# Cross attention of a decoder layer: four rows in flight, probabilities in fp16 halves transposed by DMA

## The edit

The stage of cross-attention is rewritten; the two others are not touched. Instead of a loop over pairs, all periods (-2 to 17) are written out one after another, and each handles four rows: `n` (two ahead), `cur`, `p` (one behind) and `q` (two behind). Four PSUM banks hold the scores of one tile; the other four are handed round among nine uses in a fixed order.

- Scores: 8 matmuls per tile, each on 32 array rows and 154 columns (one pair of heads), in place of 4 on 128 array rows and 308 columns.
- Softmax: VectorE takes the maximum and shifts, ScalarE takes the exponential into a layout of ten blocks of 128 (eight for 64 context tokens of two heads each, two for the last 13 tokens of eight heads each) and copies the upper fp16 half; GpSimd subtracts to get the lower half. No sum and no division of the probabilities.
- Transposes: one DMA transpose per tile moves both halves (20 blocks), in place of 16 TensorE transposes and 4 ScalarE copies.
- Values: computed as fp16 products in three terms, kept as fp16 halves with a column of ones, so that the product with the probabilities also gives the sum. 30 fp16 matmuls per tile give tokens on partitions; VectorE divides by the sum while it copies out of PSUM, and TensorE transposes the result before the output product.
- The value bias goes through the output weights into one row that GpSimd adds to `x1`. Normalisation takes one activation with scale and bias instead of two.

```diff
--- before.py
+++ after.py
...
+    TB = 8
+    TROWS = TB * TAIL
+    WINDOW = 2 * TROWS + TAIL
+    MB = HEADS // 2
+    KB = MB + 2
+    PC = KB * P
+    NBANKS = 4
+
     with ExitStack() as ctx:
         def sb(name, shape, dt=F32):
             return ctx.enter_context(nc.sbuf_tensor(name, shape, dt))
...
+        x1 = ring(5, "x1", [P, TT, C])
...
+        VM = [(sb("VM_upper_%d" % k, [P, MB, 2, XD + 1], FP16), sb("VM_lower_%d" % k, [P, MB, 2, XD], FP16))
+              for k in range(2)]
+        VR = [(sb("VR_upper_%d" % k, [P, 2, TB, XD + 1], FP16), sb("VR_lower_%d" % k, [P, 2, TB, XD], FP16))
+              for k in range(2)]
+        nmax2 = ring(2, "nmax2", [P, HEADS])
+        Sx = ring(2, "Sx", [P, HEADS, CTX])
+        Pf = ring(2, "Pf", [P, PC])
+        PH2 = ring(3, "PH2", [P, 2, PC], FP16)
+        PT2 = ring(3, "PT2", [P, 2 * KB, P], FP16)
+        ri2 = sb("ri2", [P, TT, HEADS])
+        O2 = sb("O2", [P, TT, C])
+        O2T = sb("O2T", [P, CT, T])
...
+        def periods(eng, period):
+
+
+            real = lambda r: r if 0 <= r < B else None
+            for c in range(-2, B + 2):
+                period(c, real(c + 2), real(c), real(c - 1), real(c - 2))
+
+        ORDER = [("V", 0), ("K", 2), ("PV0", -1), ("hT", -2), ("xT", 2), ("PV1", -1), ("q", 2), ("OT", -1), ("y", -1)]
+        in_bank = [(name, c + off) for c in range(-2, B + 2) for name, off in ORDER if 0 <= c + off < B]
+        BANK = {use: 4 + k % NBANKS for k, use in enumerate(in_bank)}
+        BEFORE = dict(zip(in_bank[NBANKS:], in_bank))
...
+            def transpose(r, i):
+                s_pl.wait_ge(sp, r, i + 1)
+                k = nth_tile(r, i)
+                if k >= 3:
+                    s_pv.wait_ge(sp, 0, k - 3 + 1)
+                sp.dma_start_transpose(PT2[k % 3][:, :, :], PH2[k % 3][:, :, :].rearrange("p a b -> p (a b)"))\
+                    .then_inc(s_pt[k % 3].sem, 16)
...
+            def values(r):
+
+                s_ctxl.wait_ge(pe, r, 1)
+                if r == 0:
+                    pe.wait_ge(s_pre_dve.sem, 3)
+                bank = use("V", r)
+                main, tail = ctxm[r % 3], ctxr[r % 3]
+                terms = ((0, 0), (0, 1), (1, 0))
                 for c in range(CT):
-                    m = pe.matmul(bank(r, 1)[0:CTX, 0:C], ctxT[r][:, c, :], w_x[:, 2, c, :],
-                                  start=(c == 0), stop=(c == CT - 1))
-                m.then_inc(s_kv_ps[r].sem, 1)
-
-            def transposes(b, r, k):
-
-                s_xn[k][r].wait_ge(pe, b, 2)
-                if k == 0:
-
-
-
-                    s_o2[r].wait_ge(pe, b, 0)
-                for i in range(TT):
+                    for n, (a, b) in enumerate(terms):
+                        pe.matmul(bank[:, 0:C], main[a][:, c, :], w_v2[b][:, c, :], start=(c == 0 and n == 0),
+                                  stop=False, skip_group_check=True)
+                for t in range(TB):
+                    at = TROWS - TAIL * t
+                    jj, f, a2 = t // 4, t // 2 % 2, t % 2
+                    head = 8 * f + 2 * jj + a2
                     for c in range(CT):
-                        m = pe.transpose(bank(r, 2)[:, c * T + i * P:c * T + (i + 1) * P],
-                                         xn[r][:, k, i, c * P:(c + 1) * P], ident[:, :])
-                m.then_inc(s_xnT_ps[k][r].sem, 1)
-
-            def queries(b, r):
-                s_xnT[0][r].wait_ge(pe, b, 1)
-                s_x2[r].wait_ge(pe, b, 0)
+                        for n, (a, b) in enumerate(terms):
+                            out = bank[0:TROWS, C:2 * C].rearrange("p (b t d) -> p b t d", b=2, d=XD)[:, :, t, :]
+                            cols = w_v2[b][:, c, :].rearrange("p (h j d) -> p h j d", h=2, d=4 * XD)
+                            moving = cols[:, f, :, (head % 4) * XD:(head % 4 + 1) * XD]
+                            m = pe.matmul(out, tail[a][:, c, at:at + TROWS], moving, start=False,
+                                          stop=(t == TB - 1 and c == CT - 1 and n == 2), skip_group_check=True)
+                m.then_inc(s_v_ps.sem, 1)
...
+            def scores(r, i):
+
+                s_sub.wait_ge(pe, 0, 2 * nth_tile(r, i))
+                if i == 0:
+                    if r == 0:
+                        pe.wait_ge(s_pre_act.sem, 3)
+                        pe.wait_ge(s_pre_dve.sem, 2)
+                    s_q.wait_ge(pe, r, 1)
+                    s_kp.wait_ge(pe, r, 1)
                 for f in range(CT):
-                    for n in range(2):
-                        m = pe.matmul(bank(r, 2 * f + n)[:, 0:4 * CTX], q2[r][:, f, i * P:(i + 1) * P],
-                                      Kbd[r][:, f, 4 * n:4 * n + 4, :].rearrange("p a b -> p (a b)"),
-                                      start=True, stop=True)
-                m.then_inc(s_s2[r].sem, 1)
-
-            def probs_transposes(b, r, i):
-                s_n2[r].wait_ge(pe, b, i + 1)
-                s_sub2[r].wait_ge(pe, b, 4)
-                for n in range(4):
-                    k = 4 * i + n
-
-                    if k >= 2:
-                        s_t2[r].wait_ge(pe, b, k - 1)
-                    for m4 in range(4):
-                        m = pe.transpose(bank(r, n % 2)[0:CTX, m4 * P:(m4 + 1) * P],
-                                         P2[r][:, i, 4 * n + m4, :], ident[:, :])
-                    m.then_inc(s_t2_ps[r].sem, 1)
-
-            def values(b, r):
-
-                s_t2[r].wait_ge(pe, b, 8)
-                for w in range(2):
-                    for pair in range(HEADS // 2):
-                        j, f = pair % 4, pair // 4
-                        m = pe.matmul(bank(r, 2)[32 * j:32 * (j + 1), f * T:(f + 1) * T],
-                                      Vz[r][:, pair, w, :, :].rearrange("p a b -> p (a b)"),
-                                      PT2[r][0:CTX, 2 * pair + w, :], start=(w == 0 and f == 0), stop=(w == 1),
-                                      skip_group_check=True)
-                m.then_inc(s_o2_ps[r].sem, 1)
-
-            def output(b, r):
-                s_o2[r].wait_ge(pe, b, 1)
+                    for j in range(4):
+                        rows = slice(32 * j, 32 * (j + 1))
+                        m = pe.matmul(ps[:, j, 2 * CTX * f:2 * CTX * (f + 1)], q2[r % 3][rows, f, i * P:(i + 1) * P],
+                                      Kp[r % 3][rows, f, :, :].rearrange("p a b -> p (a b)"), start=(f == 0),
+                                      stop=(f == CT - 1), skip_group_check=True)
+                m.then_inc(s_s.sem, 1)
...
+            def heads(r, i):
+
+                bank = use("PV%d" % i, r)
+                s_v.wait_ge(pe, r, 1)
+                transposed(pe, r, i)
+                pt = PT2[nth_tile(r, i) % 3]
+                for b in range(KB):
+                    upper, lower = (VM if b < MB else VR)[r % 2]
+                    k = b if b < MB else b - MB
+                    n = 2 if b < MB else TB
+                    at = (2 * b if b < MB else TB * k) * (XD + 1)
+                    out = bank[:, at:at + n * (XD + 1)]
+                    heads_ = out.rearrange("p (n d) -> p n d", n=n)[:, :, 0:XD]
+                    pe.matmul(out, pt[:, b, :], upper[:, k, :, :].rearrange("p n d -> p (n d)"), start=(b == 0),
+                              stop=False, skip_group_check=True)
+                    pe.matmul(heads_, pt[:, b, :], lower[:, k, :, :], start=False, stop=False, skip_group_check=True)
+                    m = pe.matmul(out, pt[:, KB + b, :], upper[:, k, :, :].rearrange("p n d -> p (n d)"), start=False,
+                                  stop=(b == KB - 1), skip_group_check=True)
+                m.then_inc(s_pv.sem, 1)
...
+            def period(c, n, cur, p, q):
+                if cur is not None:
+                    scores(cur, 1)
+                    values(cur)
+                if n is not None:
+                    keys(n)
+                if p is not None:
+                    heads(p, 0)
+                if q is not None:
+                    transposes(q, 1)
+                if n is not None:
+                    transposes(n, 0)
+                if p is not None:
+                    heads(p, 1)
+                if 0 <= c + 1 < B:
+                    scores(c + 1, 0) if c >= 0 else None
+                if n is not None:
+                    queries(n)
+                if c == -1:
+                    scores(0, 0)
+                if p is not None:
+                    heads_transposes(p)
+                    output(p)
+
+            periods(pe, period)
...
+            def exps(r, i):
+                k = nth_tile(r, i)
+                s_sub.wait_ge(act, r, 2 * i + 2)
+
+                if k >= 2:
+                    s_pl.wait_ge(act, 0, k - 2 + 1)
+                act.activation(Pf[k % 2][:, 0:HEADS * MAIN].rearrange("p (h k) -> p h k", k=MAIN),
+                               Sx[k % 2][:, :, 0:MAIN], ACT.Exp)
```

(182 more changed lines are left out.)

591 lines of the change are left out of this document (342 added, 249 removed).

## The program it belongs to

```python
h = layernorm(x1)                               # (16, 256, 256)
q = h @ Wq.T + bq                               # 16 heads of width 16
k, v = ctx @ Wk.T + bk, ctx @ Wv.T + bv         # ctx: (16, 77, 256)
s = einsum('bhqd,bhkd->bhqk', q, k) / sqrt(16)
o = einsum('bhqk,bhkd->bhqd', softmax(s), v)
x2 = x1 + o @ Wo.T + bo
# the feed-forward part starts from layernorm(x2), and quantises it by its largest absolute value over all rows
# it also needs its three weight matrices rounded in blocks of 32, split into fp16 halves and transposed
```

## Baseline

| | |
|---|---|
| median of 3 runs | 2022.94 us (2016.79 to 2023.33) |
| profiled execution | 2019.72 us, span 2017.9 us |
| whole span, busy | PE 1665.1, DVE 1427.3, ACT 1298.5, POOL 939.6 us |
| 1240 to 1676 us (436 us), busy | PE 312.04, DVE 268.36, ACT 194.37, POOL 154.45 us; granted clock 0.88 |
| 1279.5 to 1639.8 us (360.3 us), busy | PE 280.04, DVE 232.99, ACT 173.97, POOL 140.75 us; granted clock 0.92 |

### Its profile

One profiled execution on the slowest core, in us unless ns is written; L12 is line 12 of the kernel. 1 busy time (PEld: TensorE's weight loads), 2 busy tenths in 40 slices (PEclk: granted clock), 3 DMA queues, 4 the chain that ended last, 5 costly groups with the idle time before them and its releaser, 6 DMA issues. The chain is left out here.

```text
span 2017.9 us, 48085 instructions
## 1 busy us (share of the span) xinstructions
PE 1665.1 (83%) x17408; PEld 1318.9 (65%) x17408; DVE 1427.3 (71%) x3332; ACT 1298.5 (64%) x3150; POOL 939.6 (47%) x688
## 2 busy tenths in 40 slices
PE   3899999999999999999999985577877767980039
PEld 2678777877877877877887764355555546870038
DVE  4777877787777787777787753766666654659876
ACT  3677787787787787778778762354455544569443
POOL 0466566665665665666666552344333320004530
PEclk7999999999999999999999986799999988995569
DMA  4598998899999889889989995011111132430343
GB/s 164 124 193 177 177 189 187 177 190 190 180 180 193 182 182 187 179 185 188 184 176 193 184 187 144 1 39 36 45 34 34 34 68 91 144 131 10 125 135 125
DMA packets 553277, 279.79 MB, mean 139 GB/s; under 512 B 496896, under 2 KB 509952, under 8 KB 552704
## 3 DMA queue, kind: packets, MB, share of 16 engines
q1 hardware_dynamic: 553088, 277.27, 61.0%
HBM read 46.23 MB, written 29.36 MB: 37 GB/s over the span
## 5 line engine op out<-in xcount | busy, mean ns | idle before, releaser
L876 POOL TENSOR_TENSOR PH<-Pr,PH 128x896 f16<-128x896 f32 x256 | 483.3, 1888 | 117.0 <-ACT PH L711 117.0
L809 ACT ACTIVATE Pr<-ps,nmax 128x256 f32<-128x256 f32 (+2 forms) x1536 | 451.8, 403 | 117.2 <-DVE nmax L1066 116.8
L641 PE MATMUL ps<-QK 96*128 96x128 f32 (+2 forms) x2048 | 500.8, 373 | 3.5 <-ACT Pr L809 2.3
L856 POOL TENSOR_TENSOR st<-rot 128x512 f32<-128x512 f32 (+1 forms) x208 | 211.6, 1018 | 371.9 <-DVE rot L986 371.9
L641 PEld LDWEIGHTS ps<-QK 96*128 96x128 f32 x2048 | 292.4, 193 | 84.3 <-issue 72.0
L711 ACT ACTIVATE PH<-Pr 128x896 f16<-128x896 f32 x256 | 243.3, 950 | 26.2 <-DMA PT<-PH 11.1
L1061 DVE TENSOR_REDUCE nmax<-ps 128x2 f32<-128x512 f32 x256 | 175.2, 684 | 66.0 <-PE ps L641 65.8
L641 PE MATMUL ps<-maskb,identb 128*128 128x128 bf16 x1024 | 185.0, 221 | 0.0
L672 PE MATMUL ps<-V_upper,PT 128*128 128x33 f16 x2048 | 168.8, 178 | 13.7 <-DMA PT<-PH 13.7
L672 PEld LDWEIGHTS ps<-V_upper,PT 128*128 128x128 f16 x2048 | 162.4, 97 | 21.3 <-issue 16.5
L1833 PE MATMUL ps<-wdT_upper,oq_upper 128*128 128x256 f16 x192 | 53.4, 278 | 142.0 <-DVE oq_lower L2027 142.0
(11 more groups left out here) (248 smaller groups left out, 4611.3 us busy)
## 6 DMA issues: line engine op xcount, KB each, us to landing
QK<-st SPq DMA_DIRECT2D x768, 104.0 KB, 2.2
u_scratch<-ubuf SPq DMA_DIRECT2D x16, 768.0 KB, 3.5
ubuf<-u_scratch SPq DMA_DIRECT2D x16, 768.0 KB, 4.2
xin<-in_x SPq DMA_DIRECT2D x16, 256.0 KB, 3.4
PT<-PH SPq DMA_TRANSPOSE x256, 3.9
x_residual<-in_x SPq DMA_DIRECT2D x16, 256.0 KB, 3.4
x_scratch<-x_residual SPq DMA_DIRECT2D x16, 256.0 KB, 3.0
x<-x_scratch SPq DMA_DIRECT2D x16, 256.0 KB, 2.6
```

The lines of the kernel that those rows point to most:

```text
L641: return pe.matmul(out, left, right, start=start, stop=stop, skip_group_check=True)
L809: m = act.activation(Pr[:, h % 2, to:to + width], S[:, 64 + at:64 + at + width], ACT.Exp, bias=nmax[:, h % 2, c:c + 1])
L856: pool.tensor_tensor(out, rot1[:, k % 2, :, 0:width], rot2[:, k % 2, :, 0:width], ALU.add)\
L876: pool.tensor_tensor(both[:, 1, :], Pr[:, h % 2, :], both[:, 0, :], ALU.subtract)\
```

## On the chip

The kernel now needs 3.7% less time.

| | before | after |
|---|---|---|
| median of 4 runs, us | 2021.56 (2016.79 to 2023.33) | 1947.49 (1941.41 to 1953.02) |
| ratio | 1 | 0.9633 (95%: 0.9607 to 0.9659) |
| span of the profiled execution, us | 2017.9 | 1939.6 |

What follows compares the result with a forecast made beforehand. Chains between engines, no full engine, were taken to bound cross-attention. 15 periods saving 93 us, less some 18 us of fill and 5 us of loads and preparation, gave net 70 us: predicted 1952 us, range 1915 to 1988.

Steps and rivals of the forecast that it cites:

- The length of a row: Cross-attention: a row falls from 23.98 us to 17 to 18.5 us.
- The bound: Cross-attention row before: chains between engines bound it; TensorE is busy about 18.7 us of 23.98, VectorE 15.5.
- The path named in the forecast: Cross-attention row: loop through output, residual, statistics, normalisation, second shift, next scores, queries, head transposes, output; 17 to 18.5 us.
- two shifts on VectorE: Row path in cross-attention: two shifts of 2.9 us each, with two score products, make about half of it.
- a side remark of the forecast: Cross-attention scores: products keep 2.34 us per tile unless four row groups overlap.
- The list of removed work: Per cross-attention row: 32 TensorE transposes with ScalarE copies, VectorE's two sums and GpSimd's two divisions go.
- Two terms of TensorE's time: TensorE in a cross-attention row: score products 2.34 us per tile; small fp16 products 1 to 1.5 us per group.
- The 48 small value products: Cross-attention, last 13 tokens: added fp16 products issue 24 ns apart, 1 to 1.5 us per group.
- the 15 us forecast: Cross-attention: TensorE's estimated time per row after the change, 15 us.
- The DMA transposes: Cross-attention row: the forecast's listed path does not include them; no size was given.
- 15 periods save 93 us: Cross-attention: 15 periods save 6.2 us each, 93 us in all.
- Fill and preparation: Cross-attention's longer pipeline: two more partial periods cost some 18 us, more loads and preparation some 5 us.

## Afterwards

### Why the prediction was right, and where it was off

- **Direction, size and range held.** 1952 us was forecast, 1947.49 us measured against 2021.56 us before. The length of a row came out right although parts of its sum were off: the path, the score products and the value products. Their errors partly cancelled, and that part is luck.
- **The bound was right: a chain between engines, no full engine.** In the kernel before, TensorE was busy 18.9 us and VectorE 15.3 us of a row's 23.9 us. After the change the path goes through TensorE and ScalarE in turn, and a row takes 18.0 us; 17 to 18.5 us was forecast.
- **The path named in the forecast was wrong in part.** It ran through residual, statistics and the second shift, and two shifts on VectorE (2.9 us each) were a good part of its sum. In eight rows of the changed kernel ScalarE's exponentials never waited for a shift nor its normalisation for the statistics, and TensorE waited only for ScalarE: 2.4 us a row for the normalised rows, 1.1 us for the copy of the transposed heads. ScalarE in turn waited 3.9 us a row for the keys, which stand behind the value products on TensorE. The normalisation behind the value halves, the queries, the head transposes and the output were named rightly.
- **The main cause was only a side remark of the forecast.** It kept 2.34 us for the score products of a tile "unless four row groups overlap". They do: the 8 products (16 instructions in the trace) on 32 array rows and four PSUM banks took 0.81 us, or 1.2 to 1.4 us where the clock was lower for a part or the whole of them, and the same 8 on 128 rows took 2.26 to 2.76 us. The score products by 32 rows, put alone into the kernel before, brought it from 2021.6 to 1975.0 us, 46.6 of the 74 us. Taken back alone out of the changed kernel they cost 34.7 us (1982.2 us). The Trainium skill says that tiles of 32 rows can work in parallel, up to four at a time (TensorEngine Tiling (Array Packing), Available Configurations and Key Properties). This trace agrees, with 2.26 us against 0.81 us.
- **The list of removed work was given too much credit.** The forecast began with 32 transposes, copies, sums and divisions. With the transposes and copies left out, the kernel before took 2020.9 us, no gain: TensorE then waited 3.0 us, and the score products behind the gap took 3.81 us instead of 2.34 us. With the score products split by 32 rows, leaving the transposes out gave 1969.7 us and leaving sums and divisions out 1970.4 us, against 1975.0 us.
- **The cause of the other 28 us is shown only in part.** Two links were cut in the kernel before with its score products already split (1975.0 us). Without sums and divisions it took 1970.4 us. Without the transposes of the normalised output, which stand ahead of the next score product, it took 1970.9 us, with runs from 1958 to 1982 us. Without both it took 1940.7 us, 34 us less. So the two links together are worth as much as was missing, though by another route: that kernel has none of the changed kernel's longer fill, and its rows take 18.8 us and not 18.0. How the two links share it stays open: in rows at full clock the second gave about 1.0 us and the sums next to nothing, both 1.5 us; the rest of the 1.8 us that a row fell on average is TensorE's clock, granted at 0.92 with the links and 0.95 without. The changed kernel cuts both: the sums come with the ones column, and the output of a row is normalised and transposed one period later, in a bank that the score products don't use. That these are its means is an inference from the kernel before; neither link was put back into the changed kernel, whose granted clock is lower (0.88).
- **The last period gained twice as much as the others.** It fell from 26.6 to 15.1 us, the 14 others by 5.9 us each. In the kernel before, some 6.7 us of VectorE's work on the feed-forward weights stood ahead of the last row's first maximum (1626.59 to 1633.27 us); in the changed kernel it comes behind the last scores. With only the score products split, the last period still took 25.6 us. No run tested this order alone.
- **Two terms of TensorE's time missed in opposite directions.** Score products took about 2 us a row and not 4.7. The 48 small value products, for the last 13 context tokens, were taken at 24 ns each, 1.2 us, from products with 128 stationary columns; theirs have 104, and they took 2.32 us. With 128 columns in the changed kernel they took 1.21 us and the kernel 1927.9 us, 16 to 20 us less, so this term was on the path. By the Trainium skill a faster weight load applies when the number of weights is 128 and the type is not fp32 (TensorE: Matmul & The Clock Gate, Weight-path perf modes). The trace agrees, with weight loads of 97 ns at 128 columns and 128 ns at 104. TensorE's busy time came out near the 15 us forecast (14.5 us) because misses in both directions partly cancelled.
- **The DMA transposes were rightly left off the path:** without them the changed kernel took 1949.0 us.
- **The periods saved what was forecast, the fill cost less.** The forecast had 15 periods save 93 us; from the first maximum of the first row to that of the last it was 94.0 us, the end of the stage included. Fill and preparation were sized at 23 us and took 15: the first maximum came 4.2 us later, and the way from the last row's first maximum to feed-forward took 10.8 us more (52.3 instead of 41.5 us). 3.7 of these passed between the last store and that load, where the last weight transposes now stand.

### What to carry to other kernels

Where products with 16 or 32 contracted rows are padded to 128, try to split them by row groups, each with a PSUM bank of its own, before anything else is moved: it is a few lines, and here it gave 46.6 of 74 us. Work that fills TensorE while it waits is not a cost until something else fills the gap; ask what the clock will be without it. When a link is taken out and little happens, cut it together with the next one before calling either of them free, and compare rows at the same clock before saying that one hid the other.

### What the runs showed of the hardware that was not expected

- TensorE's clock fell behind short gaps too. In the kernel before, gaps of 0.69, 1.70 and 0.86 us with 2.0 and 0.7 us of products between them were followed by score products at 1.2 GHz (3.78 us instead of 2.34, weight loads 0.34 us instead of 0.19); without the transposes of the probabilities, one of 3.01 us was (3.81 us). With the score products split, gaps like the first three were followed by score products of 1.41 us in ten of twelve rows. With the transposes of the normalised output left out as well, gaps of 0.69 and 1.05 us were left, and the score products behind them took 0.81 us.
- An fp16 product with 104 stationary columns issues 48 ns after the one before it (2.32 us for 48), one with 128 columns 25 ns (1.21 us for 48): 24 zero columns more nearly halved the time.
- A very small operation of VectorE took as long as GpSimd's large one was running. In the changed kernel an addition over 128x2 elements takes 1.78 us when GpSimd's split (2.61 us from 1443.78) is running, and 0.17 us when it is not; both end at 1446.4 us.

```profile
1443.78 2.61 POOL L1678 TENSOR_TENSOR PH<-Pf,PH 128x1280 f16<-128x1280 f32 x1 [1.72 <-ACT PH L1521]
...
1444.63 1.78 DVE L1763 TENSOR_SCALAR xvareps<-xmeanvar 128x2 f32<-128x2 f32 x1
...
1447.45 0.17 DVE L1763 TENSOR_SCALAR xvareps<-xmeanvar 128x2 f32<-128x2 f32 x1
```

The Trainium skill says of the pair of SBUF ports that the two engines share: a VectorE operation in a two-port mode and a GpSimd operation can't hold it together, and whichever starts first has it for the whole instruction (SBUF — State Buffer, SBUF: two separate sides). The times above agree; in which mode the addition ran, the trace does not show. Whether it costs the row anything was not tried: ScalarE was still waiting for the keys until 1447.59 us.
